# Four W1 chunks in a row, two of them brought out by two engines, and the later products one step on

### What does this kernel compute?

```python
sx, sy = depthwise3x3(x, SOBEL_X), depthwise3x3(x, SOBEL_X.T)
p = concatenate([sx, sy, x], axis=1)                     # 48 channels
h = relu(einsum('bchw,oc->bohw', p, W1) + b1)            # 128 hidden
delta = einsum('bchw,oc->bohw', h, W2) + b2              # 16 channels
x = x + delta * (rand_u < 0.5)
alive = max3x3(x[:, 3]) > 0.1
x = x * alive[:, None]
out = conv3x3(relu(conv3x3(x, w1) + b1), w2) + b2 + x
```

### Which lines change?

TensorE runs the four W1 chunks of a step one after the other, then the W2 products of the step before, the mask, conv1 and conv2; mask and convolutions lie one step further back. Of the first two chunks ACT brings out the first PSUM bank and VectorE the second; of the last two ACT brings out both. ACT does the four chunks before `exceed`, and VectorE the mask before the output.

```diff
-LAG_MASK = 3
-LAG_C1 = 4
-LAG_C2 = 5
+LAG_MASK = 4
+LAG_C1 = 5
+LAG_C2 = 6
+SHARED = 2
...
 # ACT, hidden(i, q, m)
-                nc.scalar.activation(hid[:, q % 2, 4 * half:4 * half + 4, 2 * two * WH:2 * (two + 1) * WH]
-                                     .rearrange("p g (t w) -> p t g w", t=2),
-                                     ps_hid[m % 2][:].rearrange("p t (g w) -> p t g w", w=WH), ACT.Relu,
-                                     bias=bias[:, BI_HID:BI_HID + 1]).then_inc(s_hev, 1)
+                banks = 1 if m < SHARED else 2
+                nc.scalar.activation(hid[:, q % 2, 4 * half:4 * half + 4, 2 * two * WH:(2 * two + banks) * WH]
+                                     .rearrange("p g (t w) -> p t g w", t=banks),
+                                     ps_hid[m % 2][:, 0:banks].rearrange("p t (g w) -> p t g w", w=WH), ACT.Relu,
+                                     bias=bias[:, BI_HID:BI_HID + 1]).then_inc(s_hev_a, 1)
...
 # ACT, step
-                hidden(i, j, 0)
-                hidden(i, j, 1)
+                for m in range(CHUNKS):
+                    hidden(i, j, m)
                 exceed(i, j - LAG_X1)
-                hidden(i, j, 2)
-                hidden(i, j, 3)
                 conv1_out(i, j - LAG_C1)
...
 # VectorE
+            def hidden(i, q, m):
+                if not there(i, q):
+                    return
+                after(dve, s_hmm, i, CHUNKS * STEPS, CHUNKS * q + m + 1)
+                if m == 0:
+                    after(dve, s_dmm, i, STEPS, q - 1)
+                two, half = m // 2, m % 2
+                dve.tensor_scalar(hid[:, q % 2, 4 * half:4 * half + 4, (2 * two + 1) * WH:2 * (two + 1) * WH],
+                                  ps_hid[m % 2][:, 1].rearrange("p (g w) -> p g w", w=WH),
+                                  bias[:, BI_HID:BI_HID + 1], 0.0, ALU.add, ALU.max).then_inc(s_hev_v, 1)
...
             def step(i, j):
+                for m in range(SHARED):
+                    hidden(i, j, m)
                 masked_delta(i, j - LAG_X1)
                 make_x1(i, j - LAG_X1)
+                keep_alive(i, j - LAG_MASK)
                 output(i, j - LAG_C2)
-                keep_alive(i, j - LAG_MASK)
...
 # TensorE, hidden(i, q, m)
-                after(pe, s_hev, i, CHUNKS * STEPS, CHUNKS * q + m - 1)
+                after(pe, s_hev_a, i, CHUNKS * STEPS, CHUNKS * q + m - 1)
+                if m >= CHUNKS - SHARED:
+                    after(pe, s_hev_v, i, SHARED * STEPS, SHARED * q + m - 1)
 # TensorE, delta_products(i, q)
-                after(pe, s_hev, i, CHUNKS * STEPS, CHUNKS * (q + 1))
+                after(pe, s_hev_a, i, CHUNKS * STEPS, CHUNKS * (q + 1))
+                after(pe, s_hev_v, i, SHARED * STEPS, SHARED * (q + 1))
 # TensorE, step
-                hidden(i, j, 0)
-                hidden(i, j, 1)
+                for m in range(CHUNKS):
+                    hidden(i, j, m)
+                delta_products(i, j - LAG_X1)
+                mask_counts(i, j - LAG_MASK)
+                conv1(i, j - LAG_C1)
                 conv2(i, j - LAG_C2)
-                hidden(i, j, 2)
-                hidden(i, j, 3)
-                conv1(i, j - LAG_C1)
-                mask_counts(i, j - LAG_MASK)
-                delta_products(i, j)
```

More of the change, by code:

```diff
@@ L100, in build_program @@
         s_hmm = sem("s_hmm")
-        s_hev = sem("s_hev")
+        s_hev_a = sem("s_hev_a")
+        s_hev_v = sem("s_hev_v")
         s_dmm = sem("s_dmm")
```

### What does the profiler show before the change?

The page is one execution under the profiler, slowest core; times in us unless marked ns, Lnnn a source line. Parts: engine busy times, 40 slices in busy tenths (PEclk is TensorE's granted clock), DMA queues, the critical chain, the costliest instruction groups (busy, mean ns, idle before and its releaser), DMA issues.

```text
span 4947.4 us, 93511 instructions
## 1 busy us (share of the span) xinstructions
PE 4873.3 (99%) x35600; PEld 1494.1 (30%) x35600; DVE 2166.1 (44%) x3211; ACT 3498.9 (71%) x4226; POOL 3252.5 (66%) x1540
## 2 busy tenths in 40 slices
PE   5999999999999999999999999999999999999999
PEld 1233333333333333333333323333333333233332
DVE  3444444444444444444444444444444444444444
ACT  3677777777777777777777777777777777777776
POOL 6666666666766666666666666666666666666662
PEclk9999999999999999999999999999999999999999
DMA  8888888888888888878888888888888888888885
GB/s 170 182 187 191 187 193 185 192 186 191 186 191 186 191 187 191 189 189 188 190 191 186 194 186 193 187 191 189 190 188 192 186 193 185 192 185 192 185 192 119
DMA packets 505532, 923.39 MB, mean 187 GB/s; under 512 B 65916, under 2 KB 365188, under 8 KB 496388
## 3 DMA queue, kind: packets, MB, share of 16 engines
q1 hardware_dynamic: 505092, 917.41, 83.6%
HBM read 476.13 MB, written 134.25 MB: 123 GB/s over the span
## 4 chain that ended last, share of the span: by engine, by line
PE 97%; DMA 1%; ACT 1%; POOL 0%; issue 0%; SPq 0%; DVE 0%; ACTq 0%; DVEq 0%; POOLq 0%
PE ps_hid L484 39%; PE ps_c L506 38%; PE ps_delta L498 18%; PE ps_mask L517 2%; DMA ru<-in_ru 1%; ACT hid L335 0%; DMA perc<-feat 0%; ACT oskew L355 0%; DMA xs<-in_xs 0%; SPq L227 0%; ACT above L346 0%; POOL pair L289 0%; POOL pair L307 0%; POOL smooth L292 0%; POOL feat L299 0%
## 5 line engine op out<-in xcount | busy, mean ns | idle before, releaser
L335 ACT ACTIVATE hid<-ps_hid,bias 128x1024 f32<-128x1024 f32 x2048 | 2171.8, 1111 | 1046.4 <-PE ps_hid L484 1046.4
L484 PE MATMUL ps_hid<-perc,wa 48*128 48x512 f32 x8192 | 2040.7, 616 | 41.5 <-DMA perc<-feat 36.8
L432 DVE SCALAR_TENSOR_TENSOR skew<-ps_mask,x 64x512 f32<-64x512 f32 (+2 forms) x1152 | 715.2, 630 | 1649.0 <-PE ps_mask L517 1641.9
L299 POOL TENSOR_TENSOR feat<-smooth 128x1024 f32<-128x1024 f32 x256 | 524.9, 2050 | 1155.8 <-DMA perc<-feat 1155.7
L484 PEld LDWEIGHTS ps_hid<-perc,wa 48*128 48x128 f32 x8192 | 706.9, 186 | 1380.5 <-issue 1377.6
L498 PE MATMUL ps_delta<-hid,w 128*32 128x512 f32 x8192 | 979.2, 594 | 10.6 <-ACT hid L335 10.6
L506 PE MATMUL ps_c<-o,g 128*32 128x512 f32 (+2 forms) x4352 | 981.1, 574 | 8.1 <-ACT oskew L355 8.1
L506 PE MATMUL ps_c<-oskew,g 128*32 128x512 f32 (+2 forms) x4360 | 981.7, 573 | 0.5 <-ACT oskew L355 0.5
L506 PE MATMUL ps_c<-skew,g 128*32 128x512 f32 (+2 forms) x4360 | 980.9, 573 | 0.0
L506 PE MATMUL ps_c<-x,g 128*32 128x512 f32 x4096 | 979.6, 599 | 0.0
L289 POOL TENSOR_TENSOR pair<-xs 128x1290 f32<-128x1290 f32 x256 | 633.2, 2474 | 400.6 <-DMA xs<-in_xs 399.8
(11 more groups left out here) (19 smaller groups left out, 1779.4 us busy)
## 6 DMA issues: line engine op xcount, KB each, us to landing
perc<-feat SPq DMA_DIRECT2D x2048, 128.0 KB, 8.3
xs<-in_xs SPq DMA_DIRECT2D x256, 774.0 KB, 6.3
perc<-in_xk SPq DMA_DIRECT2D x512, 256.0 KB, 8.3
x<-in_xl SPq DMA_DIRECT2D x256, 512.0 KB, 10.5
out<-y SPq DMA_DIRECT2D x256, 512.0 KB, 11.0
alpha<-above SPq DMA_DIRECT2D x1536, 24.4 KB
ru<-in_ru SPq DMA_DIRECT2D x4, 1024.0 KB
g<-in_g SPq DMA_DIRECT2D x1, 448.0 KB
```

The lines of the kernel that those rows point to most:

```text
L299: pool.tensor_tensor(by_parity(b, 0), columns(smooth[:, :, 2:WP]), columns(smooth[:, :, 0:W]), ALU.subtract).then_inc(s_sx, 1)
L335: nc.scalar.activation(hid[:, q % 2, 4 * half:4 * half + 4, 2 * two * WH:2 * (two + 1) * WH] .rearrange("p g (t w) -> p t g w", t=2), ps_h ...
L432: return dve.scalar_tensor_tensor(out=dst, in0=count[lanes, first:last], scalar=0.0, in1=ring(x, here + first, last - first, XRING * TP, l ...
L484: last = nc.tensor.matmul(ps_hid[m % 2][:, n, :], wa[at:at + KROWS, :], perc[at:at + KROWS, slot, two, N * half:N * half + N], start=True, ...
```

### How fast was the old version?

| | |
|---|---|
| time, median of 3 runs | 4950.24 us (4943.72 to 4952.6) |
| profiled execution: time, span | 4949.24 us, 4947.4 us |
| granted TensorE clock, share of full | 0.998 |
| TensorE busy | 4873.3 us (99%) |
| ACT busy | 3498.9 us (71%) |
| GpSimd busy | 3252.5 us (66%) |
| VectorE busy | 2166.1 us (44%) |
| DMA packets, share of 16 engines (main queue) | 83.6% |
| chain that ended last | PE 97%, of it L484 (W1) 39%, L506 (convolutions) 38%, L498 (W2) 18% |

### What was predicted before the run?

TensorE, busy for 99% of the span, was taken to bound the kernel. A step of 9.48 - 0.33 + 0.17 = 9.32 us saves 82 us over 512 steps, less a few us of end lag: 4865 us, between 4785 and 4940.

### Did it help?

The edit cost 10.7% of the run time.

The changed kernel takes 5477.51 us (median of 4 runs, 5465.79 to 5486.68) against 4948.44 us before: 1.1067 times, 95% interval 1.1054 to 1.108. It is slower by 529 us, where 4865 us were forecast. The profiled execution has a span of 5484.8 us at a mean granted clock of 0.967.

What follows compares the result with a forecast made beforehand.

Steps and rivals of the forecast that it cites:

- TensorE bounds the kernel, so only TensorE time per step counts: Whole kernel: TensorE is busy for 99% of the span; a step, repeated 512 times, takes about 9.48 us.
- the moved products were said to keep their cost: Moved products, mask and convolutions: they keep their cost, as their inputs are older than before; no time added.
- The saving of a switch: TensorE into and out of the W1 shape: paid once a step, not twice; saves 0.33 us, x 512 = 169 us.
- The wait that was to give part of it back: Third W1 chunk, ps_hid having two buffers: TensorE waits near 0.17 us a step for the first to be brought out.
- the gain of 82 us: Whole kernel: the step falls from 9.48 to 9.32 us, and 0.16 x 512 is 82 us.
- The way to the other side that was named: VectorE's queue ends after the first chunk is ready; third chunk waits 0.5 us a step, about 5035 us; slower 0.11.

### Why was the prediction wrong?

The main cause of the slowdown: TensorE waits, at nearly every second step, for the load of the raw input channels, which the change made late without touching it. SyncE issues its DMAs in the order of a list, and this load stands behind a DMA that must wait for ACT's `above`, made from VectorE's x. With the W2 products put behind all four W1 chunks, x and `above` are ready late in a step, not early, and the load goes out 8.4 us before its use instead of 12.6. Its two DMAs have landed 9.7 us after the first went out: 2.7 us to spare before, 1.5 us of wait now. TensorE stood idle for 381 us behind them, and the granted clock fell from 0.998 to 0.967, worth another 171 us. With the load issued ahead of that wait, and nothing else changed, the time went from 5477.51 to 4960.43 us; in the unchanged kernel, the load made late alone gave 5636.14 us against 4948.75.

Point by point:

- "TensorE bounds the kernel, so only TensorE time per step counts" was true before and where the load came in time. It holds only as long as all inputs keep their lead, and the load had 2.7 us to spare, of which a move by 4.2 us left nothing.
- The step that failed: the moved products were said to keep their cost because their inputs are older than before. That looks at what the moved work reads. It leaves out what reads its result: x moved to the end of the step, and behind it, through `above` and one DMA, a list of loads that have nothing to do with x. What this left out cost 381 us of waits and 171 us of clock, where the forecast put nothing.
- The saving of a switch was right: 0.33 us a step were forecast for one time less into and out of the W1 shape. With the load issued early and short operations, that is, ACT and VectorE bringing out only a quarter of their share of the first two chunks, a step took 9.14 us, 0.34 us less than before, and the kernel 4788.56 us, 0.9679 of the time before.
- The wait that was to give part of it back, the third chunk's for the buffer of the first, was forecast at half its true size: 0.17 us, where 0.35 us were measured (the run of four chunks took 3.99 us with it, 3.64 without). The durations were right: ACT and VectorE began 1.18 us after TensorE and VectorE needed 0.751 us, as forecast. But the matmuls of the third chunk started 2.08 us after the first chunk's, not 2.00, and with the short operations, where nothing holds them, they start at 1.82: a delay of 0.26 us. The other 0.1 us falls inside the third chunk. With the short operations its weights are loaded at 1.65 us, while earlier matmuls run, and its second pair of matmuls follows the first by 0.44 us (2508.34 to 2508.78); in the changed kernel the weights are loaded only at 2.05 us, and the second pair follows after 0.50 to 0.54 us (medians of the trace). That the late weight load makes these 0.1 us is read from the two timelines and was not tried by itself. The undisturbed step is thus 9.49 us, as before, and the gain of 82 us was never there.
- The way to the other side that was named, VectorE's queue being late for the first chunk, did not happen: VectorE and ACT begin on it together (both at 2701.95), and VectorE stood idle for 614.8 us until these chunks were ready. With only the load issued earlier both still do the same work and the time is 1.0026 of the time before.

The Trainium skill, page "DMA: Bandwidth & Descriptors", section "Anatomy of one DMA — SWDGE (gpsimd) path", notes that DMA engines do not wait on semaphores and that any such wait happens on the issuing sequencer before dispatch. The section describes DMAs that GpSimd issues; these are issued by SyncE, and the trace agrees for them: the first load behind the waiting DMA went out 0.04 us after the end of that one's issue (2699.53 + 1.90, then 2701.47), none before it.

The Trainium skill, page "TensorE: Matmul & The Clock Gate", section "Architectural detail: the array is 16× 32×32, not 1× 128×128", says that the engine's queue can pull weight loads ahead of matmuls in flight. The trace agrees where the short operations free the first chunk's buffer in time (the third chunk's weights loaded at 1.65 us, 0.17 us before its matmuls start at 1.82); in the changed kernel they are loaded at 2.05 us, 0.03 us before its matmuls start at 2.08, so there the load came no earlier than the end of the wait.

### What carries over to other kernels?

When work moves within a step, follow its result forward to every queue that waits for it, SyncE's above all: what stands behind such a wait in a list is delayed with it, however unrelated, and the lead of each load against the landing of its last DMA (12.6 against 9.8 us here, before the change) tells what the move can afford. A wait of the bounding engine whose releaser the profile doesn't name is to be held against the landings of DMAs. And a new wait on TensorE can cost more than its delay: here 0.26 us of delay came to 0.35 us, most likely by a weight load that nothing hid any more, and ate a real saving of 0.34 us a step.

### What did the runs show of the hardware?

Short waits cost clock, though not each of them. In the changed kernel two steps behind waits of 2.04 and 2.30 us were granted 0.84 and 0.73 of the clock and took 10.84 and 12.53 us, not the 9.49 of an undisturbed step; a step behind a wait of 2.26 us kept 1.00. Over the span the lost clock came to nearly half as much (171 us) as the waits themselves (381 us). With the load early, and no such waits, the granted clock was 0.997.

Of two DMAs of 256 KB issued 0.5 us apart the second took longer from issue to landing: 9.3 us against 7.7 (medians in the changed kernel). All loads landed sooner in the kernel in which this one was issued ahead of the wait and apart from the others: this load after a median of 5.7 us instead of 8.3, the gathers after 4.6 instead of 8.9, by the pages; why was not tried.
